# A recommender tower on one core: first loads, gathers and round additions placed anew

## What was changed

The loads at the start are divided otherwise: the small tables come in two parts of 112 and 13 rows, the ids for the picks are spread to 128 rows and lie in another buffer, the row numbers are loaded by ScalarE's queue, the first chunk of weights goes before the constants, and TensorE waits for the constants only at the first transposed pair. The first-layer weights are loaded from job 12 on, and the ids of the later quarters at job 8. In quarters 1 to 3, VectorE adds the halves of all rounds of the first 32 jobs (before: four of these six by transfers, two not at all), at the pieces of the first layer; the rounds of jobs 32 to 49 are all added by transfers. In the first quarter, transfers add two of three rounds from job 32 on (before: from job 72). Gathers of the later quarters are spread evenly, ten jobs for a pair.

```diff
--- before.py
+++ after.py
@@ -33,6 +33,8 @@
 PICK_ROWS = 125
 PICKS = SMALL // PICK_ROWS
 
+PICK_PART = 112
+
 
 
 
@@ -74,7 +76,7 @@
 DMA = 16
 Z_LAG = 13
 EARLY_LAG = 6
-W1_POSITION = 110
+W1_POSITION = 12
 FOLD_SEMS = 8
 
 
@@ -160,8 +162,12 @@
 
 
     first, jobs, _ = ROUNDS[r]
-    if jobs != 4 or t == 0 and first < START[6] or t == QUARTERS - 1 and first >= JOBS - 13:
+    if jobs != 4 or t == 0 and first < START[4] or t == QUARTERS - 1 and first >= JOBS - 13:
         return None
+    if t > 0 and first < START[4]:
+        return "vector"
+    if t > 0 and first < START[5]:
+        return "dma"
     i = [m for m in range(len(ROUNDS)) if ROUNDS[m][1] == 4].index(r)
     if i % 3 == 2:
         return "pool" if t == QUARTERS - 1 and first > START[7] - 3 else None
@@ -169,14 +175,17 @@
 
 
 
+
 ROUND_END = {(t, jobs[-1]): r for (t, r), jobs in ROUND_JOBS.items() if len(jobs) == 4}
-FOLD_DMA, FOLD_POOL = {}, {}
+FOLD_DMA, FOLD_POOL, FOLD_VECTOR = {}, {}, {}
 for _t, _n in sorted(ROUND_END):
     _r = ROUND_END[_t, _n]
     if added_by(_t, _r) == "dma":
         FOLD_DMA[_t, _r] = len(FOLD_DMA)
     elif added_by(_t, _r) == "pool":
         FOLD_POOL[_t, _r] = len(FOLD_POOL)
+    elif added_by(_t, _r) == "vector":
+        FOLD_VECTOR[_t, _r] = len(FOLD_VECTOR)
 
 
 def place_products():
@@ -214,12 +223,7 @@
 
     if t == 0:
         return 0 if p < 2 * NAT_SLOTS else START[6] - 16 + 8 * (p - 2 * NAT_SLOTS) + n
-
-    if p < NAT_SLOTS:
-        return t * JOBS - 95 + (23 * p + 23 * n // 8) // 2
-    if p < 16:
-        return t * JOBS - 13 + 8 * (p - NAT_SLOTS) + n
-    return t * JOBS + 60 + (23 * (p - 16) + 23 * n // 8) // 2
+    return t * JOBS - 84 + 10 * p + 10 * n // 8 + (1 if p == NAT_SLOTS else 0)
 
 
 def sum_position(t, b):
@@ -243,6 +247,20 @@
 
 def y_position(t):
     return (t + 1) * JOBS + 56
+
+
+def place_vector_additions():
+
+
+    pieces = [h1_position(0, m, part) - JOBS for m in range(H1 // P) for part in range(2)]
+    out = {}
+    for t, r in FOLD_VECTOR:
+        at = min(n for n in pieces if n > ROUND_JOBS[t, r][-1] and (t, n) not in out)
+        out[t, at] = r
+    return out
+
+
+VECTOR_ADDS = place_vector_additions()
 
 
 def build(nc, tables, ids, ids_first, pick_rows, w_chunks, w1, b1, w2, b2, w3, dense_t, identity, ones_two, ones_four, out):
@@ -278,8 +296,8 @@
         four = sb("four", [P, 60])
         pick_rows_sb = sb("pick_rows_sb", [PICK_ROWS, PICKS])
 
-        small = h1[0:PICK_ROWS, :, :].rearrange("p f (k e) -> p f k e", e=E)
-        ids_spread = w1_sb[0:PICK_ROWS, 0:2 * PICKED, :].bitcast(I32)
+        small = h1[0:PICK_ROWS, 0:2 * PICKED, :].rearrange("p f (k e) -> p f k e", e=E)
+        ids_spread = z_t[:, 0:2 * PICKED, :].bitcast(I32)
         picks = prod[0:PICK_ROWS, PROD_SLOTS - PICKED * PICKS:, :, :]
 
         u = ps("u", [P, U_SLOTS, 2, QB])
@@ -305,6 +323,7 @@
         prod_ready = sem("prod_ready")
         folded = [sem(f"folded_{s}") for s in range(FOLD_SEMS)]
         pool_folded = sem("pool_folded")
+        vector_folded = sem("vector_folded")
         summed = sem("summed")
         z_copied = sem("z_copied")
         tail_ready = sem("tail_ready")
@@ -392,27 +411,25 @@
                                      ).then_inc(spread[q_slot(t, p)], DMA)
 
             sp.dma_start(ids_sb[:, 0, :], ids[:, 0, :]).then_inc(ids_loaded, DMA)
-            sp.dma_start(pick_rows_sb[:], pick_rows).then_inc(pick_rows_loaded, DMA)
             for i in range(2 * PICKED):
-                sp.dma_start(ids_spread[:, i, :], ids_first[i:i + 1, :].to_broadcast([PICK_ROWS, QB])
+                sp.dma_start(ids_spread[:, i, :], ids_first[i:i + 1, :].to_broadcast([P, QB])
                              ).then_inc(ids_spread_loaded[i], DMA)
+            load_w(0)
             sp.dma_start(ident[:], identity).then_inc(consts_loaded, DMA)
             sp.dma_start(two[:], ones_two).then_inc(consts_loaded, DMA)
             sp.dma_start(four[:], ones_four).then_inc(consts_loaded, DMA)
-            for g in range(W_SLOTS):
+            for g in range(1, W_SLOTS):
                 load_w(g)
-            sp.dma_start(ids_sb[:, 1:, :], ids[:, 1:, :]).then_inc(ids_rest_loaded, DMA)
             for j in range(END):
                 for t, p in pairs_at[j]:
                     spread_pair(t, p)
-
-                if W1_POSITION <= j < W1_POSITION + 4 * KT and (j - W1_POSITION) % 4 == 0:
-                    k = (j - W1_POSITION) // 4
-                    if k == 0:
-
-                        sp.wait_ge(picked, 2 * PICKED * PICKS)
+                if j == START[2]:
+                    sp.dma_start(ids_sb[:, 1:, :], ids[:, 1:, :]).then_inc(ids_rest_loaded, DMA)
+
+                if W1_POSITION <= j < W1_POSITION + 3 * KT and (j - W1_POSITION) % 3 == 0:
+                    k = (j - W1_POSITION) // 3
                     sp.dma_start(w1_sb[:, k, :], w1[:, k, :]).then_inc(mlp_weights_loaded, DMA)
-                if j == W1_POSITION + 4 * KT:
+                if j == W1_POSITION + 3 * KT:
                     sp.dma_start(w2_sb[:], w2).then_inc(mlp_weights_loaded, DMA)
                     sp.dma_start(w3_sb[:], w3).then_inc(mlp_weights_loaded, DMA)
                     sp.dma_start(b1_sb[:], b1).then_inc(mlp_weights_loaded, DMA)
@@ -492,9 +509,12 @@
                 rows = slice(0, DENSE_ROW if z_block == LAST else P)
                 nc.scalar.activation(z_t[rows, z_block, :], z_ps[rows, :], ACT.Copy).then_inc(z_copied, 1)
 
+            act.dma_start(pick_rows_sb[:], pick_rows).then_inc(pick_rows_loaded, DMA)
             for i in range(2 * PICKED):
-                act.dma_start(small[:, i, :, :].rearrange("p k e -> p (k e)"),
-                              tables[i].rearrange("(p k) e -> p (k e)", k=PICKS)).then_inc(small_loaded[i], DMA)
+                table = tables[i].rearrange("(p k) e -> p (k e)", k=PICKS)
+                for rows in (slice(0, PICK_PART), slice(PICK_PART, PICK_ROWS)):
+                    act.dma_start(small[rows, i, :, :].rearrange("p k e -> p (k e)"), table[rows, :]
+                                  ).then_inc(small_loaded[i], DMA)
             load_dense(0)
             for j in range(END):
                 for t, p in pairs_at[j]:
@@ -542,10 +562,16 @@
                     for f in range(2):
                         if k == 0:
                             dve.wait_ge(ids_spread_loaded[2 * p + f], DMA)
-                        nc.vector.tensor_scalar(picks[:, p * PICKS + k, f, :], ids_spread[:, 2 * p + f, :],
+                        nc.vector.tensor_scalar(picks[:, p * PICKS + k, f, :], ids_spread[0:PICK_ROWS, 2 * p + f, :],
                                                 pick_rows_sb[:, k:k + 1], None, ALU.is_equal).then_inc(picked, 1)
             for j in range(END):
                 t, n = divmod(j, JOBS)
+                if (t, n) in VECTOR_ADDS:
+                    fold = t, VECTOR_ADDS[t, n]
+                    low, high = (PROD_SLOT[t * JOBS + m] for m in ROUND_JOBS[fold][:2])
+                    dve.wait_ge(prod_ready, t * JOBS + ROUND_JOBS[fold][-1] + 1)
+                    nc.vector.tensor_tensor(prod[:, low:low + 2, :, :], prod[:, low:low + 2, :, :],
+                                            prod[:, high:high + 2, :, :], ALU.add).then_inc(vector_folded, 1)
                 if PROD_BEFORE[j] is not None:
 
                     at, m = divmod(PROD_BEFORE[j], JOBS)
@@ -578,6 +604,8 @@
             def transpose_pair(t, p):
                 g = t * PAIRS + p
 
+                if g == PICKED:
+                    pe.wait_ge(consts_loaded, 3 * DMA)
                 times = g // NAT_SLOTS + (0 if g % NAT_SLOTS < PICKED else 1)
                 pe.wait_ge(gathered[g % NAT_SLOTS], times * (2 * BT * DMA))
                 n = x_number["pair", t, p]
@@ -593,7 +621,7 @@
                 if n > 0:
                     pe.wait_ge(x_taken, n)
                 for f in range(2):
-                    pe.wait_ge(small_loaded[2 * p + f], DMA)
+                    pe.wait_ge(small_loaded[2 * p + f], 2 * DMA)
                 for k in range(PICKS):
                     for f in range(2):
                         pe.wait_ge(picked, (p * PICKS + k) * 2 + f + 1)
@@ -632,6 +660,8 @@
                         pe.wait_ge(folded[i % FOLD_SEMS], (i // FOLD_SEMS + 1) * DMA)
                     elif (t, r) in FOLD_POOL:
                         pe.wait_ge(pool_folded, FOLD_POOL[t, r] + 1)
+                    elif (t, r) in FOLD_VECTOR:
+                        pe.wait_ge(vector_folded, FOLD_VECTOR[t, r] + 1)
                 z_block = PLACES[lo][0]
                 if (lo == 0 or PLACES[lo - 1][0] != z_block) and t * KT + z_block > 0:
                     pe.wait_ge(z_copied, t * KT + z_block)
@@ -671,7 +701,6 @@
                                           start=(k == 0), stop=(k == H2 // P - 1))
                 return mm
 
-            pe.wait_ge(consts_loaded, 3 * DMA)
             for j in range(END):
                 for t, p in pairs_at[j]:
```

## What the kernel has to compute

```python
e = jnp.stack([tbl_0[ids[:, 0]], ..., tbl_39[ids[:, 39]]], axis=1)     # 2048 x 40 x 64
p, q = e[:, rowidx], e[:, colidx]                                      # 780 pairs of fields
z = jnp.einsum('bie,fie,bif->bi', p, param, q)
h = jnp.concatenate([z, dense_ctx], axis=1)
h = jnp.maximum(h @ W_top1 + b_top1, 0.0)
h = jnp.maximum(h @ W_top2 + b_top2, 0.0)
y = h @ W_top3
```

## Where the time went without the edit

| | |
|---|---|
| median of 3 runs | 1260.8 us (1260.41 to 1264.96) |
| the profiled execution | 1262.73 us, its span 1260.9 us |
| TensorE (PE) busy | 1220.4 us, 97% of the span |
| VectorE (DVE) busy | 947.4 us, 75% |
| GpSimd (POOL) busy | 747.9 us, 59% |
| ScalarE (ACT) busy | 84.6 us, 7% |
| granted TensorE clock | 1.00 in every stretch |

### One profiled run, no edit

The page is one execution under the profiler, slowest core; times in us unless marked ns, Lnnn a source line. Parts: engine busy times, 40 slices in busy tenths (PEclk is TensorE's granted clock), DMA queues, the critical chain, the costliest instruction groups (busy, mean ns, idle before and its releaser), DMA issues.

```text
span 1260.9 us, 15190 instructions
## 1 busy us (share of the span) xinstructions
PE 1220.4 (97%) x6072; PEld 427.1 (34%) x6072; DVE 947.4 (75%) x872; ACT 84.6 (7%) x137; POOL 747.9 (59%) x751
## 2 busy tenths in 40 slices
PE   2899999999999999999999999999999999999999
PEld 0333333333333333333333333333333333333333
DVE  4477789888746689889864678998884568899960
ACT  0100000000100100000100100000010010000001
POOL 6777677666735656666664465666674465644420
DMA  4333389989955779998965579998995487998840
GB/s 128 94 96 96 84 195 225 257 187 218 213 118 115 169 171 220 212 200 195 224 158 128 134 173 200 217 203 195 207 211 132 106 178 176 205 211 187 187 104 1
DMA packets 76208, 212.11 MB, mean 168 GB/s; under 512 B 20030, under 2 KB 20414, under 8 KB 62186
## 3 DMA queue, kind: packets, MB, share of 16 engines
q0 software_dynamic: 35664, 134.79, 54.9%
q1 hardware_dynamic: 39818, 75.18, 18.8%
q10 hardware_dynamic: 656, 1.16, 0.3%
HBM read 77.88 MB, written 0.01 MB: 62 GB/s over the span
## 4 chain that ended last, share of the span: by engine, by line
PE 92%; DMA 4%; DVE 2%; SPq 1%; issue 1%; ACT 1%; DVEq 0%
PE u L621 52%; PE z_ps L647 20%; PE x_ps L658 6%; PE x_ps L587 4%; DMA w_sb<-in_w_chunks 3%; PE u L616 3%; PE u L658 2%; PE x_ps L664 2%; DVE prod L562 1%; PE x_ps L600 1%; PE u L623 1%; DMA four<-in_ones_four 1%; PE u L718 1%; ACT q_sb L471 0%; PE x_ps L670 0%
## 5 line engine op out<-in xcount | busy, mean ns | idle before, releaser
L562 DVE TENSOR_TENSOR prod<-u,emb_t 128x1024 f32<-128x1024 f32 x720 | 834.2, 1217 | 199.4 <-PE u L623 197.9
L621 PE MATMUL u<-q_sb,w_sb 64*128 64x512 f32 x1520 | 729.8, 609 | 12.9 <-ACT q_sb L471 6.9
L623 PE MATMUL u<-q_sb,w_sb 64*128 64x512 f32 x1520 | 730.4, 609 | 0.0
L434 POOL DMA_INDIRECT nat<-in_tbl,ids_sb x624 | 609.0, 976 | 193.4 <-issue 188.8
L621 PEld LDWEIGHTS u<-q_sb,w_sb 64*128 64x128 f32 x1520 | 258.6, 186 | 423.1 <-issue 246.0
L647 PE MATMUL z_ps<-prod,four 128*32 128x512 f32 x1952 | 272.1, 600 | 1.5 <-DVE prod L573 1.5
L623 PEld LDWEIGHTS u<-q_sb,w_sb 64*128 64x128 f32 x1520 | 258.5, 186 | 0.0
L451 POOL DMA_DIRECT2D prod<-prod x109 | 106.0, 973 | 240.6 <-DVE prod L562 231.4
L647 PEld LDWEIGHTS z_ps<-prod,four 128*32 128x32 f32 x1952 | 52.7, 108 | 170.2 <-issue 100.4
L471 ACT ACTIVATE q_sb<-x_ps 128x512 f32<-128x512 f32 x80 | 47.9, 599 | 625.8 <-PE x_ps L587 562.5
L658 PE MATMUL x_ps<-z_t,w_sb 128*128 128x512 f32 x168 | 78.5, 607 | 0.0
(11 more groups left out here) (27 smaller groups left out, 182.2 us busy)
## 6 DMA issues: line engine op xcount, KB each, us to landing
prod<-prod POOLq DMA_DIRECT2D x109, 1024.0 KB, 9.2
w_sb<-in_w_chunks SPq DMA_DIRECT2D x160, 320.0 KB
emb_t<-q_sb SPq DMA_DIRECT2D x288, 64.0 KB
nat<-in_tbl,ids_sb POOLq DMA_INDIRECT x624
w_sb<-in_w SPq DMA_DIRECT2D x7, 256.0 KB
h<-in_tbl ACTq DMA_DIRECT2D x4, 250.0 KB
w_sb<-in_ids_first SPq DMA_DIRECT2D x4, 250.0 KB
w_sb<-in_w SPq DMA_DIRECT2D x1, 512.0 KB
```

Of the source, the lines that this page charges most:

```text
L434: nc.gpsimd.indirect_dma_start(out=nat[:, g % NAT_SLOTS, b, f, :], out_offset=None, in_=tables[2 * p + f], in_offset=bass.IndirectOffsetOn ...
L562: nc.vector.tensor_tensor(prod[:, slot, :, :], u[:, j % U_SLOTS, :, :], emb_t[:, g, half:half + 1, :].to_broadcast([P, 2, QB]), ALU.mult). ...
L621: nc.tensor.matmul(u[:, j % U_SLOTS, 0, :], w[0:E, :], q_sb[0:E, q_slot(t, p), :], start=True, stop=True)
L623: nc.tensor.matmul(u[:, j % U_SLOTS, 1, :], w[E:P, :], q_sb[E:P, q_slot(t, p), :], start=True, stop=True).then_inc(u_ready, 1)
```

## Timing with the edit

The kernel now needs 1.6% more time.

The changed kernel takes 1283.14 us (median of 4 runs, 1282.33 to 1284.57) against 1262.88 us of the kernel before beside it (the three runs of the table above and a fourth): a ratio of 1.0158, 95% interval 1.0124 to 1.0192. The profiled execution took 1282.33 us, its span 1280.5 us, 19.6 us more than before.

A forecast was written before the change was run, and what follows sets the result against it. TensorE, busy 1220.4 of 1260.9 us, was taken to bound the kernel; waits of +22 and +7 us less 13 us of shorter sums gave +16, so 1277 us, range 1265 to 1287.

The forecast's parts named there:

- The wait at the sum behind job 47: First quarter: TensorE wants this sum at 114.08 us but stands still until the first early transfer lands, +22 us.
- Landing at 137 to 139 us: First quarter: the first transfer takes the 97th gather's place at 129.9 us and lands a median 9.2 us later.
- side case: First transfer's landing: near 134 us instead, if the quicker first loads shorten the one slow gather of 4.8 us.
- Later transfers of the first quarter: Transfers up to job 72: six jobs of lag, some 6 us, against a 9.2 us landing, +7 us in all.
- Shorter sums elsewhere: Fifteen more rounds halved, 1.92 to 1.06 us each: at most 13 us saved, 5 of it in the first quarter.
- VectorE's additions free: Eighteen additions stand beside first-layer pieces, where VectorE idles, and should cost TensorE little.
- The start's win: Loads at the start: the faster start wins 8 to 10 us, all lost in the wait for the first transfer.
- The strongest way to the other side: If the gathers' stream did not hold transfers back: start's 9 us and sums' 13 us stay, about 1240 us; faster 0.08.

## Review

### Why the prediction was right

The prediction was that the change would slow the kernel to 1277 us, in a range of 1265 to 1287; it takes 1283.14 us. The main cause is the one that it gave: in the first quarter, transfers now add rounds from job 32 on, but GpSimd issues them in its own order, and the 96 gathers of pairs 2 to 13, all placed at job 0, stand ahead of the first of them. The round's products were ready near 104 us, the last gather ended at 130.4 us, the transfer started then, and TensorE stood still for 22.6 us until 137.7 us. TensorE, busy for 97% of the span before, could not make this up: the next quarter began 27.0 us later than before. With the transfers of the first quarter put back to job 72 alone, the changed kernel took 1257.67 us, by the ratio 0.7% under the kernel before; with this one part of the change alone, the kernel before took 1296.16 us, 2.4% over it; with 16 of the gathers moved behind the transfer, the wait fell to 3.1 us and the time to 1267.35 us.

Point by point:

- *The wait at the sum behind job 47, +22 us:* this sum, the first that needs one of the early transfers, came 23.6 us later than before, at 137.70 us for 114.08 us. The prediction's own landing at 137 to 139 us would have given 23 to 25 us; it wrote 22.
- *Landing at 137 to 139 us, or near 134 us if the quicker loads shorten the one slow gather:* the wait ended at 137.7 us. The side case failed: the gathers start 1.5 us earlier (3.0 us for 4.5), but the slow one among them took 7.6 us instead of 4.8, and the 96th ended at 130.4 us, for 129.6 us before.
- *Later transfers of the first quarter, +7 us of waits against 5 us of shorter sums, so +2:* from that sum to the next quarter's first piece 3.4 us were lost. Three of the five later sums stood for their transfers, 7.5 us in all (3.73, 2.03 and 1.73 us; for the last the profile names no releaser). That the 7 us fits so well is partly luck: 9.2 us against six jobs of some 6 us would be 3 us for each of the five, and two of them did not wait because their transfers had started together with the first one, at 130.4 us. With 16 gathers out of the way four sums still stood for transfers, 10.1 us in all, two of them with nothing ahead of the transfer, and the next quarter began some 11 us later than in the kernel before: the short lag is a second cost of the early transfers, besides the order.
- *Shorter sums elsewhere, 8 us of the 13, and VectorE's additions free:* 7.4 us came back over the three later quarters. The eighteen additions took 41.2 us of VectorE, 2.29 us each, and no wait for them shows among TensorE's waits. That the 7.4 us are the shorter sums' is argued from 9 x 0.86 us; no run took the later quarters' additions out alone.
- *The start's win, "lost in this wait":* right in the sum, wrong in the cause. The start won more than the 8 to 10 us, 13.7 us at the first job (27.5 us for 41.2), but nearly all of it was lost before the wait, to gathers: TensorE stood 10.5 us at transposes for rows that had not landed, where it never did before, and at pair 11's transposes, just ahead of the wait, it was 0.5 us ahead (111.94 us for 112.43). Without the long wait, with the transfers back at job 72, the next quarter began 0.2 us earlier than before, although the first job started 13.8 us earlier; with the old start in the changed kernel the ratio stayed at 1.015, and the next quarter began 4.1 us later.
- *The strongest way to the other side, 1240 us, the start and the sums both kept:* its price was wrong, since the start has little value while the gathers' stream sets when pair 11 comes; with the wait gone the kernel takes 1257.67 us.

Of the 6 us between 1277 us and the measured time, 3.6 us are in these terms: 23.6 us for 22, 3.4 us for 2 and 7.4 us for 8, or 19.6 us for 16. Another 2.0 us are in the base: the prediction added to the span of 1260.9 us, and the kernel before took 1262.88 us. The sum also left out the clock. It was at 0.50 when the long wait ended, so that a sum of eight matmuls took 1.94 us for 1.06, and it averaged 0.66 between 160 and 165 us, after another wait; how much of the 3.6 us it makes was not separated.

The Trainium skill has two rules that bear on the cause. The Trainium skill's page "PSUM — Partial Sum Buffer" (Engine vs sequencer instructions) says that GpSimd's queue is strictly first in, first out; the trace agrees: the transfer started 26 us after its products were ready, and at the end of the last gather ahead of it. The Trainium skill's page "DMA: Bandwidth & Descriptors" (SWDGE vs HWDGE vs iDMA) says that a transfer that accumulates can be issued from GpSimd alone; no run here tried another engine, but by that rule the place in GpSimd's stream is what can be changed, and the run with 16 gathers moved shows what that is worth.

### What to carry to other kernels

Before a piece of work is put on an engine that issues in order, add up what stands ahead of it in that stream, and compare when its turn comes with when its result is wanted; an engine that is busy for 59% of the span can still be the one that is waited for, in one stretch. A faster start is worth only what the next supply on the way lets through: here the gathers, eight to a pair and 1.25 us from start to start, set when the first quarter could go on. Moving the work forward in the stream is not enough if the lag to its use is shorter than its landing: with 16 gathers out of the way, the kernel with the early transfers was still 1.0% slower than with them put back. When the profile names no releaser ("issue") for a long wait, read the timeline of the engine that issues the awaited transfer.

### What the runs showed of the hardware

Near the start one gather takes far longer than the others' 0.95 us: 4.8 us in the kernel before, 3.7 and 4.4 us in the two other runs with the loads in the old order, and 7.6, 10.0 and 9.6 us in the three kernels with the new loads. It ends with VectorE's run of comparisons for the picks. The kernel before, then the changed one:

```profile
15.66 6.42 DVE L545 TENSOR_SCALAR prod<-w_sb,pick_rows_sb 125x512 f32<-125x512 int32 x16 [3.43 <-DMA w_sb<-in_ids_first]
17.36 4.84 POOL L434 DMA_INDIRECT nat<-in_tbl,ids_sb  x1 [0.30 <-issue]
```

```profile
7.87 12.36 DVE L565 TENSOR_SCALAR prod<-z_t,pick_rows_sb 125x512 f32<-125x512 int32 x31 [0.93 <-DMA z_t<-in_ids_first]
12.74 7.61 POOL L451 DMA_INDIRECT nat<-in_tbl,ids_sb  x1 [0.30 <-issue]
```

The run ends at 22.08 us and the gather at 22.20 us; in the changed kernel it is 20.23 and 20.35 us. In all six traces the long gather ends 0.11 to 0.13 us after such a run. The new loads let the 31 comparisons run without a break, 12.4 us for 6.4, so the gather caught in them could be held longer. This fits the comparisons holding the gather; no run changed them alone, so it is not shown.

TensorE's granted clock fell to 0.50, which is 1.2 of 2.4 GHz, around the waits. Windows of the changed kernel (busy us of each engine, then the clock, the DMA share and GB/s):

```profile
104.00:108.00 4.00, 3.72 (x18) 1.51 (x16) 4.00 (x5) 0.60 (x1) 2.99 (x4) 1.00 0.26 63
108.00:112.00 4.00, 0.06 (x1) 0.07 (x1) 1.83 (x2) 0.00 (x0) 2.88 (x4) 0.77 0.52 139
112.00:115.00 3.00, 3.00 (x8) 1.16 (x8) 0.00 (x0) 0.60 (x1) 2.39 (x3) 0.50 0.18 34
...
137.00:140.00 3.00, 2.30 (x10) 0.67 (x12) 0.00 (x0) 0.00 (x0) 0.00 (x0) 0.50 1.07 218
140.00:142.00 2.00, 2.00 (x8) 0.59 (x6) 0.57 (x1) 0.00 (x0) 0.00 (x0) 0.79 0.96 197
```

It fell while the engine stood 4.2 us for pair 11's rows, so that pair 11's transposes took 1.12 us for 0.66, and it was still there when the long wait ended at 137.70 us. After some 4 us of work, between 142 and 160 us, it was at 1.00 again.
